# Graph attention heads: the low part of u moves from VectorE to GpSimd, by way of a copy that ScalarE makes

## What was changed

VectorE's two subtractions a pass go. ScalarE, behind its copy of `misc` to `u_high2`, copies partitions 64 to 127 of `misc` to a new SBUF tile `u_full` as well, whose partitions 0 to 63 stay zero, and that frees `misc`. GpSimd then subtracts `u_high2` from `u_full` into `u`. TensorE waits for the first half of u at j = 5 and for the second at j = 1 of the next pass. ScalarE waits before its second copy until GpSimd has used up what `u_full` held. At the start of the stage GpSimd clears `u_full` in two memsets, and makes its two first subtractions ahead of the memsets of `begin_gpsimd`.

```diff
-                lower = sb("lower", [P, 1], ctx=ctx)
+                u_full = sb("u_full", [P, 2, HN], ctx=ctx)
...
-                    pe.wait_ge(misc_used, 5)
+                    pe.wait_ge(u_ok, 1)
                     for j in range(3):
                         scores(pe, 0, 0, j, j)
...
                                 if j < 5:
+                                    if j == 1:
+                                        pe.wait_ge(u_ok, 2 * p + 2)
                                     scores(pe, s, c, j + 3, g + 3)
                                 else:
+                                    if j == 5:
+                                        pe.wait_ge(u_ok, 2 * p + 3)
                                     scores(pe, 1 - s, xx_next, j - 5, g + 3)
...
-                def u_part(a, use, slot, k):
+                def u_part(a, use, slot, k, taken=None):
                     a.wait_ge(misc_ok, use + 1)
-                    nc.scalar.activation(u_high2[:, slot, halves(k)], misc[:], ACT.Copy).then_inc(u_high, 1)
+                    nc.scalar.activation(u_high2[:, slot, halves(k)], misc[:], ACT.Copy).then_inc(u_kept, 1)
+                    if taken is not None:
+                        wait_apart(a, u_ok, taken)
+                    nc.scalar.activation(u_full[C:P, k], misc[C:P], ACT.Copy).then_inc(misc_used, 1)
...
+                    a.wait_ge(zeroed, 2)
                     for k in range(2):
                         u_part(a, 2 + k, 0, k)
...
                                     if j in (3, 4):
-                                        u_part(a, at + U[j - 3], 1 - s, j - 3)
+                                        u_part(a, at + U[j - 3], 1 - s, j - 3, 2 * p + j - 2)
...
+                def u_low(pool, copied, kept_high, slot, k):
+
+                    wait_apart(pool, misc_used, copied)
+                    wait_apart(pool, u_kept, kept_high)
+                    nc.gpsimd.tensor_tensor(att.u[:, slot, halves(k)], u_full[:, k],
+                                            u_high2[:, slot, halves(k)].bitcast(F32), ALU.subtract).then_inc(u_ok, 1)
...
-                    nc.gpsimd.memset(lower[0:C], 0.0).then_inc(zeroed, 1)
-                    nc.gpsimd.memset(lower[C:P], 1.0).then_inc(zeroed, 1)
+                    nc.gpsimd.memset(u_full[0:C], 0.0).then_inc(zeroed, 1)
+                    nc.gpsimd.memset(u_full[C:P], 0.0).then_inc(zeroed, 1)
...
                     nc.gpsimd.tensor_copy(m_now[:], m_split[:, 0, :]).then_inc(m_ok, 1)
+                    for k in range(2):
+                        u_low(pool, 3 + k + 1, k + 1, 0, k)
                     att.begin_gpsimd(pool)
...
                                     if j in (4, 9):
                                         leaky(pool, at + CAT[j // 8], j // 8)
+                                    if j in (5, 6):
+                                        u_low(pool, at + U[j - 5] + 2, 2 * p + j - 2, 1 - s, j - 5)
...
-                def u_low(v, count, slot, k):
-                    v.wait_ge(u_high, count)
-                    nc.vector.scalar_tensor_tensor(out=att.u[:, slot, halves(k)], in0=misc[:], scalar=lower[:],
-                                                   in1=u_high2[:, slot, halves(k)].bitcast(F32), op0=ALU.mult,
-                                                   op1=ALU.subtract).then_inc(misc_used, 1)
...
-                    v.wait_ge(zeroed, 2)
-                    for k in range(2):
-                        u_low(v, k + 1, 0, k)
...
-                                    if j in (6, 7):
-                                        u_low(v, 2 * p + j - 3, 1 - s, j - 6)
```

More of the change, by code:

```diff
@@ L983, in heads @@
                 part = sb("part", [P, HN], ctx=ctx)
-                (batch_ok, values_ok, m_ok, w_ok, xx_high, u_high, cat_ok, proj_ok, zeroed) = sems(
-                    ctx, "batch_ok", "values_ok", "m_ok", "w_ok", "xx_high", "u_high", "cat_ok",
+                (batch_ok, values_ok, m_ok, w_ok, xx_high, u_kept, u_ok, cat_ok, proj_ok, zeroed) = sems(
+                    ctx, "batch_ok", "values_ok", "m_ok", "w_ok", "xx_high", "u_kept", "u_ok_h", "cat_ok",
                     "proj_ok", "zeroed_h")
```

## The computation

```python
def gat_layer(x, graph, W, b):
    h = x @ W
    s = jnp.einsum('bnd,bmd->bnm', h, h) * graph
    s = jnp.where(s == 0.0, NEG_INF, s)
    a = jax.nn.softmax(s, axis=2)
    return jnp.einsum('bnm,bmd->bnd', a, h) + b
heads = jax.vmap(lambda W, b: gat_layer(flow_x, graph, W, b))(Wh, bh)
H, B, N, D = heads.shape
cat = jnp.moveaxis(heads, 0, 2).reshape(B, N, H * D)
x = jax.nn.leaky_relu(cat, negative_slope=0.01)
out = gat_layer(x, graph, W_out, b_out)
```

## Where the time went without the edit

| | before |
|---|---|
| median of 3 runs | 2825.59 us (2825.01 to 2826.81) |
| the profiled execution: time / span | 2827.5 / 2825.7 us |
| mean granted clock of TensorE | 0.951 of full speed |
| TensorE busy | 2580.9 us, 91% |
| VectorE busy | 2340.3 us, 83% |
| ScalarE busy | 1836.7 us, 65% |
| GpSimd busy | 379.6 us, 13% |

### Its profile

One profiled execution on the slowest core, in us unless ns is written; L12 is line 12 of the kernel. 1 busy time (PEld: TensorE's weight loads), 2 busy tenths in 40 slices (PEclk: granted clock), 3 DMA queues, 4 the chain that ended last, 5 costly groups with the idle time before them and its releaser, 6 DMA issues. The chain is left out here.

```text
span 2825.7 us, 43647 instructions
## 1 busy us (share of the span) xinstructions
PE 2580.9 (91%) x12742; PEld 1473.3 (52%) x12742; DVE 2340.3 (83%) x3670; ACT 1836.7 (65%) x3292; POOL 379.6 (13%) x391
## 2 busy tenths in 40 slices
PE   5989958699999999999989999998999997999499
PEld 4855536355455445545545545554554553555277
DVE  4257774799899989989989989998998996999822
ACT  4321132488778777878768777876887785777443
POOL 1000010211111111111111111111111112000100
PEclk9989979699999999999999999999999998999799
DMA  4000000011010101100100110010100011000001
GB/s 107 0 15 0 0 0 30 8 20 18 19 19 19 20 16 22 19 18 17 23 16 19 19 19 19 19 19 16 22 15 19 19 23 41 1 0 0 0 0 30
DMA packets 63784, 50.05 MB, mean 18 GB/s; under 512 B 44376, under 2 KB 45920, under 8 KB 63456
## 3 DMA queue, kind: packets, MB, share of 16 engines
q1 hardware_dynamic: 63712, 48.98, 8.3%
HBM read 44.51 MB, written 4.46 MB: 17 GB/s over the span
## 5 line engine op out<-in xcount | busy, mean ns | idle before, releaser
L946 ACT ACTIVATE scoreh<-scoreh,lowh 128x1024 f32<-128x1024 f32 x513 | 590.2, 1151 | 213.1 <-DVE lowh L933 213.1
L923 DVE TENSOR_TENSOR scoreh<-s_psh,adjs 128x1024 f32<-128x1024 f32 x514 | 624.2, 1214 | 48.8 <-PE s_psh L1074 48.8
L933 DVE CUSTOM_DVE_ANT_0 scoreh<-scoreh,zeroh 128x1024 f32<-128x1024 f32 x513 | 639.8, 1247 | 0.0
L956 ACT ACTIVATE prob_th<-turnedh 128x512 f32<-128x512 f32 x1024 | 550.8, 591 | 33.6 <-PE turnedh L903 33.4
L903 PE MATMUL turnedh<-ident,scoreh 128*128 128x128 f32 x4096 | 569.3, 283 | 0.0
L903 PEld LDWEIGHTS turnedh<-ident,scoreh 128*128 128x128 f32 x4096 | 446.8, 143 | 128.3 <-issue 97.2
L913 PE MATMUL o_psh<-prob_th,valuesh 128*64 128x512 f32 x2064 | 499.6, 605 | 0.2 <-DVE o_norm L1259 0.2
L1071 PE MATMUL s_psh<-xx_hh,uh 128*128 128x512 f32 x1030 | 409.3, 479 | 1.5 <-DVE uh L1251 1.5
L928 DVE TENSOR_SCALAR zeroh<-scoreh 128x1024 f32<-128x1024 f32 x514 | 353.1, 687 | 0.1
L1188 POOL TENSOR_TENSOR cat<-cat,positive 128x512 f32<-128x512 f32 x130 | 166.8, 1283 | 822.6 <-ACT positive L1140 822.6
L1071 PEld LDWEIGHTS s_psh<-xx_hh,uh 128*128 128x128 f32 x1030 | 178.3, 193 | 177.0 <-issue 160.1
(11 more groups left out here) (204 smaller groups left out, 3591.5 us busy)
## 6 DMA issues: line engine op xcount, KB each, us to landing
rinv_rows<-rinv_line SPq DMA_DIRECT2D x129, 256.0 KB, 4.0
adjs<-in_adj SPq DMA_DIRECT2D x8, 512.0 KB, 7.1
rinv_line<-rinvh SPq DMA_DIRECT2D x129, 2.0 KB, 1.4
res<-in_x SPq DMA_DIRECT2D x8, 256.0 KB, 4.8
res_kept<-res SPq DMA_DIRECT2D x1, 2048.0 KB, 6.3
res_again<-res_kept SPq DMA_DIRECT2D x1, 2048.0 KB, 8.1
out<-res_again SPq DMA_DIRECT2D x8, 256.0 KB, 2.6
w_heads<-in_L_gnn_Wh SPq DMA_DIRECT2D x2, 256.0 KB
```

The costliest lines, as they stand in the source:

```text
L923: nc.vector.tensor_tensor(self.score[:, j % 4, :], self.s_ps[j % 2][:], adjs[:, j, :], ALU.mult)\
L933: nc.vector.tensor_tensor_reduce(self.score[:, j % 4, :], self.score[:, j % 4, :], self.zero[:, j % 2, :], 1.0, 3.0e38, ALU.add, ALU.min, ...
L946: nc.scalar.activation(self.score[:, j % 4, :], self.score[:, j % 4, :], ACT.Exp, scale=-1.0, bias=self.low[:, slot, j:j + 1], accum_out=s ...
L956: nc.scalar.activation(self.prob_t[:, j // 4, 4 * k:4 * k + 4, (j % 4) * P:(j % 4 + 1) * P], self.turned[k][:].rearrange("p (m n) -> p m n ...
```

## Expected

TensorE was taken to set the pace in the heads' stage. Losing 0.15 us in 64 heads (about 10 us), plus about 1 us at the start, less perhaps 3 us behind batch changes, gave about +8 us: 2833 us, range 2812 to 2846.

## On the chip

The kernel now needs 0.88% more time.

The changed kernel took 2851.39 us (median of 4 runs, 2850.09 to 2851.72) where the kernel before took 2826.1 us (2825.01 to 2826.81): a ratio of 1.0088, 95% interval 1.0072 to 1.0104. It is slower by 25 us; the forecast was 2833 us, and the time lies above its range (2812 to 2846 us).

What follows compares the result with a forecast made beforehand.

Steps and rivals of the forecast that it cites:

- The main cause: Behind the product of the second half, ScalarE's second copy delays its copies of turned scores; TensorE loses 0.1 to 0.2 us a head.
- GpSimd's subtractions would be in time: GpSimd's two operations of about 1.28 us end before TensorE's new waits, the first by about 3 us, second some 8 us.
- the price of the copy: ScalarE's second copy costs about 0.50 us of issue, as between u_high and the exponential, the extra wait perhaps 0.1 us.
- The slack: Before TensorE's turn overwrites what ScalarE's two copies of turned scores read: some 0.55 us for the first, 0.45 us for the second.
- can't win back: Inside a batch TensorE's instructions follow without a gap, so its loss of 0.1 to 0.2 us a head stays lost.
- It buys nothing directly: Taking 1.46 us a head from VectorE in the heads' stage gains nothing directly, as it already has some 0.6 us slack.
- The small terms: Beside the heads' about 10 us: about 1 us added at the start, perhaps 3 us given back behind changes of batch.
- The start: At the stage's start, two larger memsets and a longer way to u add about 1 us.
- The changes of batch: Behind the changes of batch, where TensorE waits for VectorE, a lighter VectorE may give 3 us back.
- The rival: ScalarE's copy fits the slack; lighter VectorE halves o_norm waits, shortens batch changes: about 2810 us; chance of over 0.2% faster 0.20.

## Review

### Why the prediction was right in direction and wrong in size

**The main cause was named.** The forecast said that ScalarE's second copy of the second half of u would hold up its copies of turned scores, and with them TensorE's turn of a tile at j = 5. That is what costs the time: with that second copy alone added to the kernel before, the kernel took 2852.88 us, ratio 1.0087, against 2851.39 us, ratio 1.0088, for the whole change; with the copy of the second half moved behind the copies of turned scores, the whole change took 2817.23 us, ratio 0.9955. The forecast also said that GpSimd's subtractions would be in time, the first by 3 us and the second by 8 us. In the changed kernel the first ends 3.2 us ahead of its use (1305.31 to 1308.52) and the second about 13 us (1309.67 to 1323.1); TensorE shows no wait for them in the loop, and with VectorE doing them the loss stayed (2849.55 us).

**The step that failed: the price of the copy.** The forecast took about 0.50 us of issue for the copy and 0.1 us for the wait ahead of it, against slacks of 0.55 and 0.45 us, so a loss of 0.1 to 0.2 us a head. The slack was sized about right: in the kernel before the turn was due 2.71 us after the copy to u_high began, and the first copy of turned scores ended 2.22 us after it, which leaves 0.49 us. But the copies came 0.89 us later, not 0.6 us, and the turn 0.47 us late. The wait counted for nothing (without it 2853.24 us, the same spacing). The rest lies in the form of the copy. It covers partitions 64 to 127 alone and takes 0.59 to 0.60 us like a full one, but it lies between its neighbours without overlap: it starts 0.63 us after u_high, the exponential 0.62 us after it, and the copies of turned scores come 1.27 us behind the exponential, where operations over all partitions are 0.50, 0.50 and 1.13 us apart. Each of the three starts only when the operation before it has ended; the copies of turned scores, at 1309.41, when the exponential's accumulator has been read (1309.19 for 0.19 us), where in the kernel before they began 0.10 us ahead of that end. Over all 128 partitions the same copy brought the steps to 0.49, 0.48 and 1.13 us, the turn to 0.05 us late and the pass from 27.62 to 27.22 us, where the kernel before has 27.355 us. In the Trainium skill, "ScalarE: Activation LUTs", section "What ACT_TABLE_LOAD costs", back-to-back ACTIVATEs are said to overlap by about 93 ns. The trace agrees for the full-width copies, which last 0.60 us and start 0.49 to 0.50 us apart; for the copy over 64 partitions it doesn't, and the measurement decides. Where a price is taken from a neighbour, the neighbour must have the same form.

**A second step that failed: a loss at the turn that TensorE "can't win back".** The forecast took TensorE's instructions to follow each other without a gap, so that every loss at the turn would be a loss of the pass. They had a hidden gap. In the kernel before, TensorE's last small product of a head (`project`) waited some 0.2 us for `cat`, at the end of a chain over three engines: VectorE's mask, ScalarE's exponential and its two operations for `cat`, GpSimd's addition. The trace shows it as a weight load waiting for "issue" (52.7 us in 59 times), inside an interval of 1.95 us that looks like work. With the second copy alone added to the kernel before, so that VectorE's load is what it was, this fell to 28.6 us in 58 times, and a pass took 27.62 us as in the changed kernel. A later turn thus covers the wait: of the 0.5 us that the turn loses (0.47 us of start and 0.05 us because it lasts longer, 1.14 and not 1.09 us), 0.24 us were lost already, and 0.27 us a pass remain. By these numbers the forecast's own loss of 0.1 to 0.2 us at the turn would have cost the pass nothing.

**VectorE's relief.** "It buys nothing directly" held for the change as given: with or without VectorE's subtractions a pass takes 27.62 us as long as the turn is late. It fails once the copy is out of the way. With the copy moved and VectorE relieved, `project` doesn't wait (28.8 us in 59 times) and a pass took 27.12 us against 27.355 us before; with VectorE's subtractions put back into that kernel it took 27.32 us, and the kernel 2827.68 us, ratio 1.0005.

**The small terms.** The passes inside a batch came to +15.0 us where the forecast had about +10 us for all heads, so the copy isn't the whole of the miss. The start was put at +1 us, for larger memsets and a longer way to u. It was +3.4 us from the stage's first memset to the first `project`. The two larger memsets take 0.94 us each where those of `lower` took 0.09 us, but with them in place and VectorE subtracting, that stretch took 59.1 and 59.5 us in two traces against 58.9 us before; with GpSimd subtracting it took 61.7 to 62.3 us in four. So most of it comes from GpSimd's order: its first subtractions push its long memset beside VectorE's first marking of zeros, which took 3.74 us and not 1.45 us. The changes of batch were to give 3 us back; their seven steps together became 3.9 us longer, of which 1.9 us would be the same 0.27 us a pass, and the rest is no more than these steps differ between traces (271.1 to 277.4 us). VectorE's lighter load gave no sign of a gain there: TensorE's waits for o_norm behind them went from 21.6 to 24.3 us in seven times. Another 2.2 us lie behind the last `project` and aren't the change's.

**The rival.** The forecast's other side was that the copy fits in the slack and a lighter VectorE shortens the way elsewhere: about 2810 us. It describes roughly what the kernel does once the copy is off the path (2817.23 us), though the gain is made at `cat`, inside a batch, and not behind the changes of batch.

**What did not cost.** VectorE's masking went from 1247 to 1341 ns on average, 0.75 us a head, and single ones from 1.21 to 1.73 us beside GpSimd's subtraction and the cast of m_now behind it. In the Trainium skill, "GPSIMD Engine Reference", section "8. Key points", GpSimd shares its SBUF interfaces with VectorE and contends with instructions that have two SBUF inputs, as the masking does; the trace agrees, with those numbers. It set no end in the loop: with VectorE subtracting, the masking took 1267 ns and a pass the same 27.62 us.

### What to carry to other kernels

Before moving work off a busy engine onto one with idle time, look at where in its order the new work stands: ScalarE had 23% of its time free in the heads' stage (busy for 1303.1 of 1690 us), yet one 0.6 us copy ahead of an operation with 0.49 us of slack cost 0.27 us in each head, and the same copy two operations later cost nothing. Two delays in one pass needn't add up: where a later engine already waits, part of a new delay can be free, and the pass loses only what goes beyond. A TensorE that looks gapless may still wait: compare the interval between two starts with the same interval elsewhere in the loop, and mistrust "issue" on a weight load whose operand another engine has only just finished.

### What the runs showed of the hardware

- A ScalarE copy of 64x512 from PSUM (partitions 64 to 127) lasts 0.59 us, as long as one of 128x512, and costs more beside its neighbours: the three steps from the copy before it to the copies of turned scores took 2.52 us, against 2.10 us with the full-width form. It was seen in the loops of the kernels with the narrow copy, and at the stage's start (0.62 us between the two copies). The full-width form differs both in the number of partitions and in where they start (0 and not 64); which of the two matters wasn't tried.
- The third of these steps lies between two operations over all partitions, the exponential and the copies of turned scores, and still took 1.27 us and not 1.13 us. These copies are the first to read PSUM after the narrow one. That this is the reason isn't shown.
- Between two copies of ScalarE, a wait that is already fulfilled, with an empty instruction behind it, took no measurable time: 0.63 us from start to start with it and without it.
- A VectorE operation of 128x1024 from SBUF to SBUF with one input (the marking of zeros) took 3.74 us beside GpSimd's memset of 128x4096, and 0.69 us where GpSimd did nothing.
